# Biases of q and k as one-row matmuls into PSUM, one VectorE instruction per feature map, and a carry slot in the scan of the states

## The chip, the cores and the metric

The kernel runs on 8 NeuronCores of one Trainium2 chip (two dies of four cores). Each core computes one half of the output of one of four sequences; the cores don't exchange data. The time is that of the slowest core, in microseconds on the device. Engine names in the profile: PE is TensorE's matmuls, PEld its weight loads, DVE is VectorE, ACT is ScalarE, POOL is GpSimd, SP is the engine that issues the loads and stores.

## The reference, cut to what matters

The program is a stack: a cumulative attention block with layer norms, a small linear layer with signs as weights, four layers of causal linear attention with an MLP, and a mixture of eight experts. The change touches the attention of the four layers. Per layer l, with 16 heads of 8 features:

```
q = x @ Wq[l] + bq[l]        k = x @ Wk[l] + bk[l]        v = x @ Wv[l] + bv[l]
f(t) = elu(t) + 1            # = max(t + 1, min(exp(t), 1))
KVcum, Kcum = exclusive sums over the chunks of f(k)^T v and f(k)
out = (f(q) KVcum + tril(f(q) f(k)^T) v) / (f(q) Kcum + tril-row-sums + 1e-6)
x = LN(x + out @ Wo[l] + bo[l]);  x = LN(x + gelu(x @ W1 + b1) @ W2 + b2)
```

All data are fp32. A matmul of fp32 shows in the trace as two passes, each with its own weight load.

## The kernel before

A core holds one sequence of 512 tokens, as two groups of T = 256 tokens. The four layers are run as UNITS = 8 units, unit u being layer u // 2 and group u % 2; group 1 needs the state that group 0 leaves. Inside a unit the tokens are cut into NC = 8 chunks of C = 32. Each engine has its own instruction list, written out by hand, in program order; semaphores are the only link between the lists. A loop over u on each engine interleaves the attention of unit u with the MLP of unit u - 1. The projections of unit u wait for xT of its group, which norm2_to_features of unit u - 2 gives (ScalarE, L786).

What the steps of a unit are, by engine:

- TensorE: project_keys (L393), project_values (L403), project_queries (L399), five keep_clock (L329: multiplications of the identity whose result nobody reads), keys_to_tokens (L318), norm1_to_features of the unit before (L480), states (L420), mlp_up (L491), scores (L433), denominators (L439), mlp_down (L501), scores again, attend_before (L452: the state times the queries), attend_within (L462), one keep_clock, norm2_to_features (L510), output (L471).
- ScalarE: exp of the keys (L742) and of the queries (L746) with the bias as a column, the layer norms' rsqrt by Ln and Exp (L664, L666), copies out of PSUM, spread_queries (L761), gelu (L766).
- VectorE: residual_sum1 (L1051) with its statistics, bias_values (v_tm, L999), keys_map (k_min L985, kT L987), norm1 (z, L886), queries_map (q_min L992, qT L994), sum_keys (k_sum, L1012), three keys_g (L1006), prefix_states (kv L1018, in group 1 the addition of the other group's last state L1024, then the scan L1027), eight spread_last_values (L285), mask_scores (L1034), residual_sum2 (L1063), norm2 (L886), divide (attT, L1045).
- GpSimd: residual1 (two instructions, L1316 and L1320, released by z), the fourth keys_g (L1293), qk_sum (L1311), eight copies of values (L285), residual2 (L1326, L1330).

The scores wait for all four keys_g, for the spread queries and for kv, whose source lies in the same PSUM banks. Unit 1 differs: its keys are projected inside unit 0, between the second scores and attend_before, and its queries behind attend_within. Ahead of the loop stand the first blocks (part0), with VectorE working on L955 and L957 (w_sign) between the norms and the first cumulative sum, and GpSimd clearing tiles by memset (L1273, L1274). SP's list loads x, cols0, w0, x, then cols_l, w_qkv, rows_l and the rest. k_ps (bank 1) takes the projected keys and later their transposes, q_ps shares bank 0 with the denominators.

The two lines of a map, before:

```
dve.tensor_scalar(k_min[:, :], k_exp[:, :], 1.0, None, ALU.min).then_inc(s_km, 1)
dve.wait_ge(s_km, u + 1)
dve.scalar_tensor_tensor(out=kT[:, u % 2], in0=k_ps, scalar=bias_one[:, layer(u), 1:2],
                         in1=k_min[:, :], op0=ALU.add, op1=ALU.max).then_inc(s_k, 1)
```

Of the kernel before, what the change touches and what calls it, by code (L numbers as in the profile page):

```python
# [14 lines left out]
T = S // G  # L15
NT = T // 128
L = 4
# [21 lines left out]
def build(nc, a, out):  # L39
# [6 lines left out]
    with ctx:  # L46
# [11 lines left out]
        same_g_wide = sb("same_g_wide", [128, C, NC])  # L58
        scan_keep = sb("scan_keep", [128, C, NC])
        of_head = sb("of_head", [128, HEADS])  # L60
# [16 lines left out]
        cols_l = sb("cols_l", [128, L, 6 + NF])  # L77
        bias_one = sb("bias_one", [128, L, 2])
        rows_l = sb("rows_l", [128, L, 7, 128])
# [24 lines left out]
        k_exp = sb("k_exp", [128, T])  # L104
        q_min = sb("q_min", [128, T])
        k_min = sb("k_min", [128, T])
        qT = sb("qT", [128, 2, T])
# [6 lines left out]
        probs = sb("probs", [128, 2, NC, 128])  # L114
        kv = sb("kv", [128, 2, C, NC])
        state = sb("state", [128, 2, C, NC])
        k_sum = sb("k_sum", [128, 2, T])
# [94 lines left out]
        def over_tiles(row):  # L212
# [6 lines left out]
        ld_r0 = sem("ld_r0")  # L219
        ld_a = sem("ld_a")  # L220
        ld_o = sem("ld_o")
        ld_1 = sem("ld_1")
# [22 lines left out]
                             "pe_z1T", "pe_h", "pe_y2", "pe_z2T"))  # L245
        s_qe, s_ke, s_qm, s_km, s_q, s_k, s_v, s_vg, s_vd, s_kg, s_kp, s_qj, s_ktm = (
            sem(n) for n in ("s_qe", "s_ke", "s_qm", "s_km", "s_q", "s_k", "s_v", "s_vg", "s_vd", "s_kg",
                             "s_kp", "s_qj", "s_ktm"))
# [39 lines left out]
        def _(sp):  # L288

            x_v = a["x"].rearrange("(g t p) d -> g p t d", p=128, t=NT)  # L290
            for g in range(G):
                sp.dma_start(x_in[:, g], x_v[g]).then_inc(ld_x[g], 16)
                if g == 0:
                    sp.dma_start(cols0[:, :], a["cols0"]).then_inc(ld_c0, 16)
                    sp.dma_start(w0[:, :, :], a["w0"].rearrange("n i o -> i n o")).then_inc(ld_w0, 16)
            sp.dma_start(cols_l[:, :, :], a["cols_l"].rearrange("l i n -> i l n")).then_inc(ld_a, 16)
            sp.dma_start(w_qkv[:, :, :, :], a["w_qkv"].rearrange("l n i o -> i l n o")).then_inc(ld_a, 16)
# [17 lines left out]
        def _(pe):  # L315
# [69 lines left out]


            def project_keys(u):
                if u == 0:
                    pe.wait_ge(ld_a, 48)
                pe.wait_ge(s_xT, u + 1)  # L390
                if u:
                    pe.wait_ge(s_ktm, u)
                pe.matmul(k_ps, w_qkv[:, layer(u), 1, :], xT[:, group(u)], start=True, stop=True).then_inc(pe_k, 1)  # L393

            def project_queries(u):
                if u:
                    pe.wait_ge(s_q, u)
                    pe.wait_ge(s_ld, u)
                pe.matmul(q_ps, w_qkv[:, layer(u), 0, :], xT[:, group(u)], start=True, stop=True).then_inc(pe_q, 1)  # L399

# [41 lines left out]
            def attend_before(u):  # L442

                pe.wait_ge(s_st, u + 1)
                if u:
                    pe.wait_ge(s_y1, u)
                first = 1 if group(u) == 0 else 0
                for n in range(first, NC):
                    for j in range(4):
                        q = slice(32 * j, 32 * j + 32)  # L450
                        before = state[q, u % 2, :, n - 1] if n else state[q, (u - 1) % 2, :, NC - 1]
                        pe.matmul(o_ps[q, n * C:(n + 1) * C], before, qT[q, u % 2, n * C:(n + 1) * C],  # L452
                                  start=(n == first), stop=False, skip_group_check=True)
# [121 lines left out]

            pe.wait_ge(c_zero, 4)
            for u in range(UNITS + 1):
                if u < UNITS:
                    if u != 1:
                        project_keys(u)  # L580
                    project_values(u)
                    if u != 1:
                        project_queries(u)
                        keep_clock(5)
                if u == 0:
# [29 lines left out]
                if u < UNITS:  # L615
                    scores(u, 1)
                    if u == 0:
                        project_keys(1)
                    attend_before(u)
                    attend_within(u)  # L620
                    if u == 0:
                        project_queries(1)
                    keep_clock(1)
                if u and u - 1 < UNITS - G:
                    norm2_to_features(u - 1)
                if u < UNITS:
                    output(u)

            tokens_to_features(0)
# [30 lines left out]
        def _(act):  # L660
# [77 lines left out]
            def exp_keys(u):  # L738
                if u == 0:
                    act.wait_ge(ld_a, 48)  # L740
                act.wait_ge(pe_k, u + 1)
                act.activation(k_exp[:, :], k_ps, ACT.Exp, bias=cols_l[:, layer(u), 1:2]).then_inc(s_ke, 1)  # L742

            def exp_queries(u):
                act.wait_ge(pe_q, u + 1)
                act.activation(q_exp[:, :], q_ps, ACT.Exp, bias=cols_l[:, layer(u), 0:1]).then_inc(s_qe, 1)  # L746

# [40 lines left out]

            act.wait_ge(c_zero, 4)
            for u in range(UNITS + 1):  # L790
# [84 lines left out]
        def _(dve):  # L875
# [78 lines left out]
            dve.wait_ge(ld_w0, 16)  # L954
            dve.tensor_scalar(w0_sign[:, :], w0[:, 3, :], 0.0, 2.0, ALU.is_ge, ALU.mult).then_inc(v_sgn, 1)  # L955
            dve.wait_ge(v_sgn, 1)
            dve.tensor_scalar(w0_sign[:, :], w0_sign[:, :], -1.0, None, ALU.add).then_inc(v_sgn, 1)  # L957
# [18 lines left out]

            dve.wait_ge(ld_a, 48)
            dve.tensor_scalar(bias_one[:, :, :], cols_l[:, :, 0:2], 1.0, None, ALU.add).then_inc(v_one, 1)

            def keys_map(u):  # L980

                if u == 0:
                    dve.wait_ge(v_one, 1)
                dve.wait_ge(s_ke, u + 1)
                dve.tensor_scalar(k_min[:, :], k_exp[:, :], 1.0, None, ALU.min).then_inc(s_km, 1)  # L985
                dve.wait_ge(s_km, u + 1)
                dve.scalar_tensor_tensor(out=kT[:, u % 2], in0=k_ps, scalar=bias_one[:, layer(u), 1:2],  # L987
                                         in1=k_min[:, :], op0=ALU.add, op1=ALU.max).then_inc(s_k, 1)

            def queries_map(u):  # L990
                dve.wait_ge(s_qe, u + 1)
                dve.tensor_scalar(q_min[:, :], q_exp[:, :], 1.0, None, ALU.min).then_inc(s_qm, 1)  # L992
                dve.wait_ge(s_qm, u + 1)
                dve.scalar_tensor_tensor(out=qT[:, u % 2], in0=q_ps, scalar=bias_one[:, layer(u), 0:1],  # L994
                                         in1=q_min[:, :], op0=ALU.add, op1=ALU.max).then_inc(s_q, 1)

# [12 lines left out]
            def sum_keys(u):  # L1009
                p = u % 2  # L1010
                first = group(u) == 0
                dve.tensor_tensor_scan(k_sum[:, p], one_row, kT[:, p], 0.0 if first else k_sum[:, 1 - p, T - 1:T],  # L1012
                                       ALU.mult, ALU.add).then_inc(s_ks, 1)

            def prefix_states(u):
                p = u % 2
                dve.wait_ge(pe_kv, u + 1)
                dve.tensor_tensor(kv[:, p].rearrange("p c (t r) -> p c t r", t=NT),  # L1018
                                  kv_ps.rearrange("p r (t c) -> p c t r", t=NT),
# [3 lines left out]
                if group(u):  # L1023
                    dve.tensor_tensor(kv[:, p, :, 0:1], kv[:, p, :, 0:1], state[:, 1 - p, :, NC - 1:NC], ALU.add)\  # L1024
                        .then_inc(s_kc, 1)
                    dve.wait_ge(s_kc, layer(u) + 1)
# [80 lines left out]

            dve.wait_ge(c_zero, 4)
            for u in range(UNITS + 1):
# [127 lines left out]
        def _(pool):  # L1237
# [4 lines left out]
            pool.memset(att_eps[:, :], ATT_EPS).then_inc(c_set, 1)  # L1242
            pool.wait_ge(c_set, 4)
            pool.affine_select(out=ident[:, :], in_=ones[:, :], compare_op=ALU.is_equal, fill=0.0, base=0,  # L1244
# [27 lines left out]
            for p in range(2):  # L1272
                pool.memset(queries_j[:, p], 0.0).then_inc(c_zero, 1)  # L1273
                pool.memset(values_g[:, p], 0.0).then_inc(c_zero, 1)  # L1274
            pool.memset(gate_t[:, :, :, :], 0.0).then_inc(c_zero, 1)
            pool.wait_ge(c_zero, 5)

# [18 lines left out]
            def spread_first_values(u):  # L1296
# [6 lines left out]
                for k in range(8):  # L1303
                    if k:
                        pool.wait_ge(s_vg, 8 * u + k)
                    spread_values(pool, u, k // 4, k % 4).then_inc(s_vg, 1)

            def weigh_key_sums(u):
# [37 lines left out]

            for u in range(UNITS):
                if u == 1:
                    spread_last_keys(u)
# [93 lines left out]
```

## Time and profile before

| what | value |
|---|---|
| median of three runs | 190.93 us (190.82 to 190.95) |
| the profiled execution | 190.28 us |
| its span, slowest core (core 4) | 188.5 us (the cores: 185.6 to 188.5) |
| PE, DVE, ACT, POOL busy | 166.9, 146.1, 107.3, 74.4 us |
| mean granted clock, core 4 | 0.946 of 2.4 GHz |

The span runs from the first to the last instruction of a core; the execution's own time has 1.8 us more around it. Busy time is a sum over very different stages: up to about 28 us stand the first blocks, then units 0 and 1, from 57 to 140 us the repeating units 2 to 7, and behind them the experts. The granted clock is a share of 2.4 GHz; it has two levels, 0.50 (1.2 GHz) and 1.00.

### The profile page before, as it was taken

The page shows a single profiled execution, that of the slowest core. Times are in us where ns is not written, and L with a number is a line of the kernel's source. Part 1 is how long each engine was busy: PE and PEld are TensorE (multiplying, and loading weights), DVE is VectorE, ACT ScalarE, POOL GpSimd, SP SyncE. Part 2 cuts the span into 40 slices and gives each one's busy share as a digit, 9 for nine tenths or more (in the row PEclk, how much of TensorE's full clock was granted, in tenths as well). Part 3 has the DMA queues.
Part 4 walks back from the last instruction along what each step waited for, and adds up shares of the span by engine and source line. Part 5 has one row for each costly group of instructions (what it writes and reads, how often), then busy time and mean ns, then how long its engine had stood idle before and what let it go on. Part 6 is the DMA issues. An engine that isn't in the chain of part 4 may idle for free.

```text
span 188.5 us, 6118 instructions; the slowest of 8 cores (185.6 to 188.5 us)
## 1 busy us (share of the span) xinstructions
PE 166.9 (89%) x2494; PEld 148.2 (79%) x2494; DVE 146.1 (78%) x458; ACT 107.3 (57%) x234; POOL 74.4 (39%) x169
## 2 busy tenths in 40 slices
PE   6486858699799899899899899899899999999992
PEld 6355538588798798798798798788788899999982
DVE  1388757989677987988988979979987373899954
ACT  3254343424954965956956956956936546552452
POOL 7960001751863813813814823833704334100020
PEclk9957558879999999999999999999999999999999
DMA  3999873995000000000000000000000000000000
GB/s 77 219 252 161 256 241 72 362 311 166 5 3 0 3 3 2 3 3 3 0 3 3 0 7 2 3 5 0 5 3 0 3 0 0 2 3 0 0 3 28
DMA packets 7852, 10.45 MB, mean 55 GB/s; under 512 B 1168, under 2 KB 4624, under 8 KB 7696
## 3 DMA queue, kind: packets, MB, share of 16 engines
q1 hardware_dynamic: 7824, 10.06, 19.9%
q8 instruction: 20, 0.33, 0.7%
q14 instruction: 8, 0.07, 0.1%
HBM read 9.93 MB, written 0.13 MB: 53 GB/s over the span
## 4 chain that ended last, share of the span: by engine, by line
PE 50%; DVE 33%; ACT 7%; issue 3%; DMA 3%; POOL 1%; SPq 1%; DVEq 0%; ACTq 0%
PE bank L433 8%; DVE keys_g L1006 7%; PE bank L501 7%; PE bank L550 6%; PE bank L543 5%; PE bank L452 4%; DMA x_in<-in_x 3%; PE bank L393 3%; PE bank L329 3%; PE bank L462 3%; DVE bn L878 3%; DVE k_sum L1012 2%; DVE z L886 2%; PE bank L403 2%; PE bank L439 2%
## 5 line engine op out<-in xcount | busy, mean ns | idle before, releaser
L329 PE MATMUL bank<-ident 128*128 128x128 f32 x172 | 26.8, 301 | 1.5 <-POOL ident L1244 1.5
L329 PEld LDWEIGHTS bank<-ident 128*128 128x128 f32 x172 | 24.5, 211 | 2.4 <-POOL ident L1244 1.5
L433 PEld LDWEIGHTS bank<-queries_j,keys_g 128*128 128x128 f32 x128 | 17.0, 205 | 6.3 <-DVE keys_g L1006 5.3
L433 PE MATMUL bank<-queries_j,keys_g 128*128 128x128 f32 x128 | 18.7, 293 | 3.6 <-DVE kv L1018 3.0
L285 POOL COPY values_g<-v_tm 32x64 f32<-32x64 f32 x64 | 17.4, 272 | 5.2 <-POOL qk_sum L1311 1.7
L664 ACT ACTIVATE lv<-mv,ln_eps 128x2 f32<-128x2 f32 (+1 forms) x24 | 7.1, 295 | 18.7 <-DVE mv L881 17.7
L1316 POOL TENSOR_TENSOR res<-z,rows_l 128x256 f32<-128x256 f32 x8 | 6.4, 802 | 28.3 <-DVE z L886 28.3
L851 ACT ACTIVATE hidden<-bank 128x512 f32<-128x512 f32 x16 | 9.5, 597 | 14.0 <-PE bank L543 14.0
L285 DVE COPY values_g<-v_tm 32x64 f32<-32x64 f32 x64 | 15.6, 244 | 2.0
L550 PE MATMUL bank<-we,hidden 128*128 128x128 f32 x128 | 17.1, 277 | 0.0
L543 PE MATMUL bank<-ownT,we 128*128 128x128 f32 x128 | 16.7, 276 | 0.0
L501 PEld LDWEIGHTS bank<-w,hidden 128*128 128x128 f32 x128 | 15.5, 192 | 0.9 <-ACT hidden L766 0.6
L501 PE MATMUL bank<-w,hidden 128*128 128x128 f32 x128 | 15.8, 276 | 0.2 <-ACT hidden L766 0.2
L491 PE MATMUL bank<-x1T,w 128*128 128x256 f32 x64 | 16.0, 392 | 0.0
L550 PEld LDWEIGHTS bank<-we,hidden 128*128 128x128 f32 x128 | 15.6, 192 | 0.0
L543 PEld LDWEIGHTS bank<-ownT,we 128*128 128x128 f32 x128 | 15.4, 192 | 0.0
L1006 DVE TENSOR_SCALAR keys_g<-kT,same_g 128x256 f32<-128x256 f32 x24 | 14.0, 637 | 0.0
L761 ACT ACTIVATE queries_j<-qT 32x256 f32<-32x256 f32 x32 | 13.1, 410 | 0.6
L491 PEld LDWEIGHTS bank<-x1T,w 128*128 128x128 f32 x64 | 11.5, 189 | 1.7 <-ACT x1T L750 0.2
L766 ACT ACTIVATE hidden<-bank,cols_l 128x256 f32<-128x256 f32 x32 | 12.7, 473 | 0.1
L1293 POOL TENSOR_SCALAR keys_g<-kT,same_g 128x256 f32<-128x256 f32 x8 | 4.0, 506 | 21.2 <-DVE kT L987 21.2
L1326 POOL TENSOR_TENSOR res<-z,rows_l 128x256 f32<-128x256 f32 x6 | 4.4, 726 | 19.3 <-DVE z L886 19.3
(190 smaller groups left out, 371.4 us busy)
## 6 DMA issues: line engine op xcount, KB each, us to landing
we<-in_we SPq DMA_DIRECT2D x1, 2048.0 KB, 13.8
rows_l<-in_rows_l SPq DMA_DIRECT2D x1, 1792.0 KB, 14.4
w<-in_w SPq DMA_DIRECT2D x1, 1024.0 KB, 17.7
w_qkv<-in_w_qkv SPq DMA_DIRECT2D x1, 768.0 KB, 7.5
x_in<-in_x SPq DMA_DIRECT2D x2, 128.0 KB, 4.1
w<-in_w SPq DMA_DIRECT2D x1, 256.0 KB, 5.9
w_o<-in_w_o SPq DMA_DIRECT2D x1, 256.0 KB, 15.3
rows<-in_rows SPq DMA_DIRECT2D x1, 192.0 KB, 12.6
```

Source lines behind the costliest of these rows:

```text
L285: return eng.tensor_copy(dst[:, :, r, :, g, :], src[:, :, :, g, :])
L329: pe.matmul(banks[bank][:, 0:128], ident[:, :], ident[:, :], start=True, stop=True)
L433: mm = pe.matmul(s_ps[i][:, k * 128:(k + 1) * 128], keys_g[:, u % 2, n, :, :], queries_j[:, u % 2, n, :, :], start=True, stop=True)
L452: pe.matmul(o_ps[q, n * C:(n + 1) * C], before, qT[q, u % 2, n * C:(n + 1) * C], start=(n == first), stop=False, skip_group_check=True)
L491: mm = pe.matmul(h_ps[f], w_1[:, layer(u), f * 128:(f + 1) * 128], x1T[:, u % 2], start=True, stop=True)
L501: mm = pe.matmul(y2_ps[:, t * 128:(t + 1) * 128], hidden[:, u % 2, f, t * 128:(t + 1) * 128], w_2[:, layer(u), f, :], start=(f == 0 and t ...
L543: mm = pe.matmul(u_ps[i % 3][:, f * 128:(f + 1) * 128], we_1[:, e, f * 128:(f + 1) * 128], ownT[:, g, :], start=True, stop=True)
L550: mm = pe.matmul(y_ps(i), h_e[:, i % 4, f * 128:(f + 1) * 128], we_2[:, i % E, f, :], start=(f == 0), stop=(f == NF - 1))
L761: act.activation(queries_j[q, u % 2, :, j, :], qT[q, u % 2].rearrange("p (n c) -> p n c", c=C), ACT.Copy).then_inc(s_qj, 1)
L766: act.activation(hidden[:, u % 2, f], h_ps[f], ACT.Gelu, bias=cols_l[:, layer(u), 6 + f:7 + f])\
L851: act.activation(h_e[:, i % 4, :], u_ps[i % 3][:, :], ACT.Gelu).then_inc(a_u, 1)
L1006: dve.tensor_scalar(keys_g[:, u % 2, :, g, :], kT[:, u % 2].rearrange("p (n c) -> p n c", c=C), same_g[:, g:g + 1], None, ALU.mult).then_i ...
```

## The change

The bias of q and of k, plus one, is added on TensorE: a matmul with one row of weights (rows_qk, 1 x 128) and one row of ones (1 x 256) opens the accumulation in k_ps or q_ps, and the projection goes on top of it. PSUM then holds t + 1, ScalarE takes exp with -1 as its bias, and a map is one instruction on VectorE: the larger of PSUM and min(exp, 1). The two bias matmuls of units 2 to 7 are issued behind the output matmuls of the unit before; those of unit 0 ahead of the loop, behind the wait for the first xT; those of unit 1 in front of its keys inside unit 0. keep_clock behind the queries goes from five to three, but not in unit 0. The rows come by a load of their own, after the second x, and VectorE adds one to them between L955 and L957; the addition to bias_one (L978) goes away. The kv and state tiles get a ninth slot per column: slot 0 holds the state that enters the unit, zero for group 0, copied by GpSimd for group 1 (carry_states), and the scan runs over 9 x 32 columns instead of 8 x 32; the addition L1024 goes away. attend_before reads slot n. GpSimd sets two more constants at its start and clears the slot.

```diff
-        scan_keep = sb("scan_keep", [128, C, NC])
+        scan_keep = sb("scan_keep", [128, C, NC + 1])
...
+            sp.dma_start(rows_qk[:, :, :, :], a["rows_qk"].unsqueeze(0)).then_inc(ld_b, 16)
             sp.dma_start(cols_l[:, :, :], a["cols_l"].rearrange("l i n -> i l n")).then_inc(ld_a, 16)
...
+            def bias_keys(u):
+                if u == 0:
+                    pe.wait_ge(v_one, 1)
+                    pe.wait_ge(s_xT, 1)
+                else:
+                    pe.wait_ge(s_ktm, u)
+                pe.matmul(k_ps, rows_qk[:, layer(u), 1, :], ones_row[:, :], start=True, stop=False)
+
             def project_keys(u):
                 if u == 0:
                     pe.wait_ge(ld_a, 48)
                 pe.wait_ge(s_xT, u + 1)
-                if u:
-                    pe.wait_ge(s_ktm, u)
-                pe.matmul(k_ps, w_qkv[:, layer(u), 1, :], xT[:, group(u)], start=True, stop=True).then_inc(pe_k, 1)
-
-            def project_queries(u):
+                pe.matmul(k_ps, w_qkv[:, layer(u), 1, :], xT[:, group(u)], start=False, stop=True).then_inc(pe_k, 1)
+
+            def bias_queries(u):
                 if u:
                     pe.wait_ge(s_q, u)
                     pe.wait_ge(s_ld, u)
-                pe.matmul(q_ps, w_qkv[:, layer(u), 0, :], xT[:, group(u)], start=True, stop=True).then_inc(pe_q, 1)
+                pe.matmul(q_ps, rows_qk[:, layer(u), 0, :], ones_row[:, :], start=True, stop=False)
+
+            def project_queries(u):
+                pe.matmul(q_ps, w_qkv[:, layer(u), 0, :], xT[:, group(u)], start=False, stop=True).then_inc(pe_q, 1)
...
-                        before = state[q, u % 2, :, n - 1] if n else state[q, (u - 1) % 2, :, NC - 1]
-                        pe.matmul(o_ps[q, n * C:(n + 1) * C], before, qT[q, u % 2, n * C:(n + 1) * C],
+                        pe.matmul(o_ps[q, n * C:(n + 1) * C], state[q, u % 2, :, n], qT[q, u % 2, n * C:(n + 1) * C],
...
-            pe.wait_ge(c_zero, 4)
+            pe.wait_ge(c_zero, 5)
+            bias_keys(0)
+            bias_queries(0)
             for u in range(UNITS + 1):
...
-                        keep_clock(5)
+                        keep_clock(3 if u else 5)
...
                     if u == 0:
+                        bias_keys(1)
+                        bias_queries(1)
                         project_keys(1)
...
                 if u < UNITS:
                     output(u)
+                if 1 <= u < UNITS - 1:
+                    bias_keys(u + 1)
+                    bias_queries(u + 1)
...
-                act.activation(k_exp[:, :], k_ps, ACT.Exp, bias=cols_l[:, layer(u), 1:2]).then_inc(s_ke, 1)
+                act.activation(k_exp[:, :], k_ps, ACT.Exp, bias=minus_one[:, 0:1]).then_inc(s_ke, 1)
...
+            dve.wait_ge(ld_b, 16)
+            dve.tensor_scalar(rows_qk[:, :, :, :], rows_qk[:, :, :, :], 1.0, None, ALU.add).then_inc(v_one, 1)
             dve.wait_ge(v_sgn, 1)
...
-                dve.tensor_scalar(k_min[:, :], k_exp[:, :], 1.0, None, ALU.min).then_inc(s_km, 1)
-                dve.wait_ge(s_km, u + 1)
-                dve.scalar_tensor_tensor(out=kT[:, u % 2], in0=k_ps, scalar=bias_one[:, layer(u), 1:2],
-                                         in1=k_min[:, :], op0=ALU.add, op1=ALU.max).then_inc(s_k, 1)
+                dve.scalar_tensor_tensor(out=kT[:, u % 2], in0=k_exp[:, :], scalar=1.0, in1=k_ps, op0=ALU.min,
+                                         op1=ALU.max).then_inc(s_k, 1)
...
             def sum_keys(u):
...
+                dve.wait_ge(s_k, u + 1)
...
                 if group(u):
-                    dve.tensor_tensor(kv[:, p, :, 0:1], kv[:, p, :, 0:1], state[:, 1 - p, :, NC - 1:NC], ALU.add)\
-                        .then_inc(s_kc, 1)
                     dve.wait_ge(s_kc, layer(u) + 1)
...
+            pool.memset(minus_one[:, :], -1.0).then_inc(c_set, 1)
+            pool.memset(ones_row[:, :], 1.0).then_inc(c_set, 1)
...
+            pool.memset(kv[:, 0, :, 0:1], 0.0).then_inc(c_zero, 1)
...
+            def carry_states(u):
+
+                pool.wait_ge(s_st, u)
+                pool.tensor_copy(kv[:, 1, :, 0:1], state[:, 0, :, NC:NC + 1]).then_inc(s_kc, 1)
...
             for u in range(UNITS):
+                if group(u):
+                    carry_states(u)
```

The map of the queries and their exp change in the same way as those of the keys.

## Rows read from the trace of the kernel before

**Rows 1.** Busy us, unit 5: stretch, PE, PEld, DVE, ACT, POOL, clock, DMA.

```profile
98.70:112.60 13.90, 13.15 (x266) 11.65 (x265) 12.31 (x37) 9.82 (x21) 6.46 (x15) 1.00 0.01 2
```

**Rows 2.** Chain of waits through unit 5: start us, us, what.

```profile
99.42 0.70 PE bank L393 x2
...
100.59 0.42 DVE v_tm L999
101.02 0.21 DVE k_min L985
...
101.25 0.48 DVE kT L987
...
102.25 0.21 DVE q_min L992
...
102.49 0.48 DVE qT L994
...
103.63 1.89 DVE keys_g L1006 x3
...
106.00 1.13 PE bank L433 x8
```

**Rows 3.** Timeline of TensorE, unit 5: start, us, line, operation, count.

```profile
98.97 0.39 PE L471 MATMUL bank<-w_o,attT 128*128 128x128 f32 x2
...
100.39 0.60 PE L399 MATMUL bank<-xT,w_qkv 128*128 128x256 f32 x2
100.83 1.28 PE L329 MATMUL bank<-ident 128*128 128x128 f32 x10
```

**Rows 4.** Timelines: GpSimd in unit 5, then VectorE in unit 1.

```profile
102.33 0.73 POOL L1316 TENSOR_TENSOR res<-z,rows_l 128x256 f32<-128x256 f32 x1 [2.65 <-DVE z L886]
...
104.61 0.75 POOL L1311 TENSOR_TENSOR qk_sum<-qT,k_sum 128x256 f32<-128x256 f32 x1
...
42.83 0.87 DVE L1006 TENSOR_SCALAR keys_g<-kT,same_g 128x256 f32<-128x256 f32 x3
```

**Rows 5.** Groups of VectorE by line and form: count; busy us, mean ns; idle.

```profile
L985 DVE TENSOR_SCALAR k_min<-k_exp 128x256 f32<-128x256 f32 x8 | 2.3, 284 | 0.0
...
L1024 DVE TENSOR_TENSOR kv<-kv,state 128x32 f32<-128x32 f32 x4 | 1.0, 256 | 0.1
...
L1192 DVE TENSOR_SCALAR qT<-k_sum,least 32x512 f32<-32x512 f32 x1 | 0.5, 468 | 0.0
```

**Rows 6.** Timelines of the start: VectorE, GpSimd, SP.

```profile
11.27 0.93 DVE L957 TENSOR_SCALAR w_sign<-w_sign 128x128 f32<-128x128 f32 x1
12.55 0.69 DVE L910 TENSOR_TENSOR_SCAN probs<-ones,probs 128x256 f32<-128x256 f32 x1 [0.34 <-ACT probs L686]
...
11.11 1.02 POOL L1274 MEMSET values_g<- 128x1024 f32 x1
...
3.86 4.04 SPq L298 DMA_DIRECT2D rows_l<-in_rows_l  x1
```

**Rows 7.** DMA issues: KB each, us from issue to landing.

```profile
rows_l<-in_rows_l SPq DMA_DIRECT2D x1, 1792.0 KB, 14.4
...
cols_l<-in_cols_l SPq DMA_DIRECT2D x1, 20.0 KB, 5.4
```

**Rows 8.** Timelines around unit 0 projections: TensorE, then VectorE.

```profile
27.88 1.06 PE L393 MATMUL bank<-xT,w_qkv 128*128 128x256 f32 x2
28.74 1.06 PE L403 MATMUL bank<-w_qkv,xT 128*128 128x128 f32 x4
...
29.91 0.42 DVE L999 TENSOR_TENSOR v_tm<-bank,rows_l 128x256 f32<-128x256 f32 x1 [0.81 <-PE bank L403]
```

**Rows 9.** Busy times, one microsecond of the same stretch.

```profile
29.00:30.00 1.00, 1.00 (x6) 0.97 (x6) 0.20 (x3) 0.47 (x1) 0.00 (x0) 0.65 0.04 7
```

**Rows 10.** Timelines around unit 1's projections: TensorE, then VectorE.

```profile
40.16 0.60 PE L393 MATMUL bank<-xT,w_qkv 128*128 128x256 f32 x2
...
44.35 0.41 DVE L1051 TENSOR_TENSOR y<-bank,res 128x256 f32<-128x256 f32 x1
```

More of the change, by code:

```diff
@@ L77, in build @@
         cols_l = sb("cols_l", [128, L, 6 + NF])
-        bias_one = sb("bias_one", [128, L, 2])
+        rows_qk = sb("rows_qk", [1, L, 2, 128])
+        ones_row = sb("ones_row", [1, T])
+        minus_one = sb("minus_one", [128, 1])
         rows_l = sb("rows_l", [128, L, 7, 128])
@@ L104, in build @@
         k_exp = sb("k_exp", [128, T])
-        q_min = sb("q_min", [128, T])
-        k_min = sb("k_min", [128, T])
         qT = sb("qT", [128, 2, T])
@@ L114, in build @@
         probs = sb("probs", [128, 2, NC, 128])
-        kv = sb("kv", [128, 2, C, NC])
-        state = sb("state", [128, 2, C, NC])
+        kv = sb("kv", [128, 2, C, NC + 1])
+        state = sb("state", [128, 2, C, NC + 1])
         k_sum = sb("k_sum", [128, 2, T])
@@ L220, in build @@
         ld_a = sem("ld_a")
+        ld_b = sem("ld_b")
         ld_o = sem("ld_o")
@@ L245, in build @@
                              "pe_z1T", "pe_h", "pe_y2", "pe_z2T"))
-        s_qe, s_ke, s_qm, s_km, s_q, s_k, s_v, s_vg, s_vd, s_kg, s_kp, s_qj, s_ktm = (
-            sem(n) for n in ("s_qe", "s_ke", "s_qm", "s_km", "s_q", "s_k", "s_v", "s_vg", "s_vd", "s_kg",
+        s_qe, s_ke, s_q, s_k, s_v, s_vg, s_vd, s_kg, s_kp, s_qj, s_ktm = (
+            sem(n) for n in ("s_qe", "s_ke", "s_q", "s_k", "s_v", "s_vg", "s_vd", "s_kg",
                              "s_kp", "s_qj", "s_ktm"))
@@ L741, in exp_keys @@
                 act.wait_ge(pe_k, u + 1)
-                act.activation(k_exp[:, :], k_ps, ACT.Exp, bias=cols_l[:, layer(u), 1:2]).then_inc(s_ke, 1)
+                act.activation(k_exp[:, :], k_ps, ACT.Exp, bias=minus_one[:, 0:1]).then_inc(s_ke, 1)
             def exp_queries(u):
                 act.wait_ge(pe_q, u + 1)
-                act.activation(q_exp[:, :], q_ps, ACT.Exp, bias=cols_l[:, layer(u), 0:1]).then_inc(s_qe, 1)
+                act.activation(q_exp[:, :], q_ps, ACT.Exp, bias=minus_one[:, 0:1]).then_inc(s_qe, 1)
             def norm1_to_features(u):
@@ L787, in norm2_to_features @@
                                scale=cols_l[:, layer(u), 4:5]).then_inc(s_xT, 1)
-            act.wait_ge(c_zero, 4)
+            act.wait_ge(c_zero, 5)
             for u in range(UNITS + 1):
@@ L974, in _ @@
             clip(1)
-            dve.wait_ge(ld_a, 48)
-            dve.tensor_scalar(bias_one[:, :, :], cols_l[:, :, 0:2], 1.0, None, ALU.add).then_inc(v_one, 1)
             def keys_map(u):
                 if u == 0:
-                    dve.wait_ge(v_one, 1)
+                    dve.wait_ge(ld_a, 48)
                 dve.wait_ge(s_ke, u + 1)
-                dve.tensor_scalar(k_min[:, :], k_exp[:, :], 1.0, None, ALU.min).then_inc(s_km, 1)
-                dve.wait_ge(s_km, u + 1)
-                dve.scalar_tensor_tensor(out=kT[:, u % 2], in0=k_ps, scalar=bias_one[:, layer(u), 1:2],
-                                         in1=k_min[:, :], op0=ALU.add, op1=ALU.max).then_inc(s_k, 1)
+                dve.scalar_tensor_tensor(out=kT[:, u % 2], in0=k_exp[:, :], scalar=1.0, in1=k_ps, op0=ALU.min,
+                                         op1=ALU.max).then_inc(s_k, 1)
             def queries_map(u):
                 dve.wait_ge(s_qe, u + 1)
[L992 to L995, printed above, removed]
+                dve.scalar_tensor_tensor(out=qT[:, u % 2], in0=q_exp[:, :], scalar=1.0, in1=q_ps, op0=ALU.min,
+                                         op1=ALU.max).then_inc(s_q, 1)
             def bias_values(u):
@@ L1017, in prefix_states @@
                 dve.wait_ge(pe_kv, u + 1)
-                dve.tensor_tensor(kv[:, p].rearrange("p c (t r) -> p c t r", t=NT),
+                dve.tensor_tensor(kv[:, p, :, 1:].rearrange("p c (t r) -> p c t r", t=NT),
                                   kv_ps.rearrange("p r (t c) -> p c t r", t=NT),
@@ L1106, in final_norm @@
                 normalise(x3[:, g], y3[:, g], mv0[:, g], rs0[:, g], f_rs, f_z, n + 2)
-            dve.wait_ge(c_zero, 4)
+            dve.wait_ge(c_zero, 5)
             for u in range(UNITS + 1):
@@ L1242, in _ @@
             pool.memset(att_eps[:, :], ATT_EPS).then_inc(c_set, 1)
-            pool.wait_ge(c_set, 4)
+            pool.memset(minus_one[:, :], -1.0).then_inc(c_set, 1)
+            pool.memset(ones_row[:, :], 1.0).then_inc(c_set, 1)
+            pool.wait_ge(c_set, 6)
             pool.affine_select(out=ident[:, :], in_=ones[:, :], compare_op=ALU.is_equal, fill=0.0, base=0,
@@ L1274, in _ @@
                 pool.memset(values_g[:, p], 0.0).then_inc(c_zero, 1)
+            pool.memset(kv[:, 0, :, 0:1], 0.0).then_inc(c_zero, 1)
             pool.memset(gate_t[:, :, :, :], 0.0).then_inc(c_zero, 1)
-            pool.wait_ge(c_zero, 5)
+            pool.wait_ge(c_zero, 6)
             def sum_rows(k):
@@ L1416 @@
         "rows0": np.stack([at["bo"][0], at["gf"], at["bef"]]),
+        "rows_qk": np.stack([at["bq"], at["bk"]], axis=1),
         "w_qkv": np.stack([at["Wq"], at["Wk"], at["Wv"]], axis=1),
```

## The prediction

> **What bounds the kernel now.** I read the busy times by unit first, then the chain of waits, then the timelines of single engines at the four places that the edit touches. The window of one unit shows TensorE busy for 13.15 of 13.9 us at a granted clock of 1.00, the upper of its two levels [rows 1]; that says little, since part of it is matmuls whose only purpose is to hold the clock. The chain is the view that counts. Units 2 to 7 repeat one pattern, about 13.8 us each; unit 5 stands for the six [rows 2]. The reader should see an alternation: TensorE projects keys and values once xT is there, then everything is VectorE in one row (v_tm, k_min, kT, two z, q_min, qT, k_sum, three keys_g, kv) until TensorE starts the scores at 106.00. From there TensorE runs without a gap until the transposes that yield the next xT. So a delay of the projections is a delay of VectorE's row, and a delay of the scores is a delay of the unit. Three things sit close to that chain and I looked at each: when TensorE is free before xT [rows 3], what GpSimd does under the keys_g [rows 4], and what the start and the first two units look like [rows 6 to 10].
>
> **Units 2 to 7, the price.** The bias matmuls of a unit stand in TensorE's queue behind the previous unit's output matmuls and ahead of its projections. A matmul here is two passes; a pass over 256 columns at full clock takes 0.22 us (the query projection's two start at 100.39, the next work at 100.83) [rows 3]. The trace has no matmul with a single row. The nearest are these full-height ones of the same 256 columns, so I take their price, 4 passes or 0.85 to 0.88 us a unit; the other bound is nothing. The Trainium skill (TensorE: Matmul & The Clock Gate, "Why this matters for your kernels") says that a lone matmul with few rows takes as long as one with 128; by it the price is the full one, and no row of this trace shows it.
>
> What is there to hide it? The last output pair starts at 98.97, a pass each 0.11 us, so TensorE is free at 99.19; xT lets the projection start at 99.42 [rows 2, 3]. The cover is 0.23 us. The bias ends near 99.19 + 0.85 = 100.04, so the keys start 0.62 us late. Behind the pair they run back to back: keys and values took 0.97 us before (99.42 to 100.39) and are worth 4 x 0.22 = 0.88, so the values, and with them v_tm, come about 0.52 us late. VectorE is no cushion: the chain comes to v_tm (100.59) straight from the value projections. The waits themselves (on the key transposes' eviction, on q and on the denominators of the unit before) have long been met when that queue position is reached.
>
> **The same units, the gain.** Dropping k_min brings kT forward by 0.23 us (101.02 to 101.25), dropping q_min brings qT forward by 0.24 (102.25 to 102.49) [rows 2]. The fused instruction reads one PSUM and one SBUF operand as its predecessor did, so I price it alike, 0.48. On VectorE's order alone the scores would therefore start 0.52 - 0.23 - 0.24 = 0.05 us late. But the second saving meets GpSimd. When z is done (102.25) GpSimd starts four instructions in a row: two for the residual, one keys_g, one qk_sum, ending at 105.36 [rows 4]. VectorE's three keys_g take 0.87 us together where GpSimd is idle (unit 1) and 1.89 us here, and the third ends at 105.52, 0.16 us after GpSimd's last [rows 2, 4]. That reads as VectorE being let through between GpSimd's instructions; then the end of the keys_g hangs on z, not on qT. The Trainium skill (SBUF — State Buffer, "SBUF: two separate sides") describes a port pair of the two engines that one instruction holds to its end while the other is blocked; by it the 0.24 us of q_min are lost, and the trace agrees with it in the 0.16 us. So I count only what moves z: 0.52 - 0.23 = +0.29 us a unit, 6 x 0.29 = **+1.74 us**. keep_clock cut from five to three gives back only time in which TensorE would wait for kT: kT comes near 102.03, the shorter run ends near 102.0.
>
> The state edit is off the path. The removed addition (0.26 us, four times) [rows 5] and the scan with one ninth more columns come after kv, when the scores are already released; VectorE then works on spreads and masks that TensorE reaches later. The copy goes to GpSimd at the head of odd units, where it idles 2.65 us before the residual [rows 4], and its input is one unit old: nothing. If that cover were gone, it would cost one small GpSimd instruction, some 0.2 us, in each odd unit.
>
> **The start.** VectorE gets one instruction over 1,024 elements of one partition between the two w_sign instructions. From 256 elements in 0.284 us (k_min) and 512 in 0.468 [rows 5], 1,024 cost about 0.84 (an estimate). VectorE has 0.34 us idle ahead of the first scan at 12.55 [rows 6], and this scan heads the chain of the first block. Alone that is +0.5. But w_sign, 128 elements, took 0.93 us and ended when GpSimd's memset did (12.20 and 12.13) [rows 6], so the new one may wait for another memset of 1 us; on the other side two small memsets ahead shift GpSimd's clearing by some 0.3 us, which may shorten the wait of z just before. I take **+0.4**, between -0.1 and +1.0. The rows travel in one more transfer, some 0.5 us of SP's queue, ahead of cols_l. That one is issued before 3.86 and lands 5.4 us later, so by 9.3 [rows 6, 7]; VectorE asks for the new one at about 11.2. The later loads move by 0.5 us; rows_l, landed 14.4 us after 3.86, is first needed with the keys at 27.88. GpSimd's new memsets end within a microsecond of its old ones, their readers come with the same keys.
>
> **Unit 0.** Its bias pair needs xT of the first group, so it goes between the last block matmul and the keys, at 27.88. A pair of passes takes 0.86 us there (27.88 to 28.74) [rows 8]: TensorE runs at the lower of its two levels, 1.2 GHz, and the mean grant of 0.65 between 29 and 30 puts the rise to 2.4 GHz at about 29.7 [rows 9]. The four bias passes fill the slow stretch and the projections run at the upper level behind them: v_tm moves from 29.91 to about 30.66. VectorE saves 0.47 there, but its next step waits for the ffn transposes, which stand behind the queries and five keep_clock matmuls: **+0.75**, between +0.3 and +1.0.
>
> **Unit 1's projections** are inside unit 0, between its second scores and its inner products. TensorE runs there without a gap, the keys from 40.16 [rows 10]; the pair adds 0.85, and the output of unit 0 with it. VectorE, which held y back until 44.35, saves q_min: 0.85 - 0.24 = **+0.6**, between +0.2 and +0.85 (unit 1 itself then waits on ScalarE and TensorE, as before).
>
> **Sum:** 0.4 + 0.75 + 0.6 + 1.74 = +3.5 us. The profiled execution took 190.28 us (188.5 of span, 1.8 around it) and would take 193.8; the median of the runs lies 0.65 above it, so the forecast for a median is 190.93 + 3.5 = **194.4 us**, with a range of its own of 193.2 to 195.4 from the bounds of the start and of units 0 and 1.
>
> **Rivals.** *VectorE's order decides, not GpSimd.* If the keys_g slip in ahead of GpSimd when q_min is gone, a unit loses 0.05 and not 0.29: 6 x 0.05 + 1.75 = +2.05, **193.0**. For it: it takes only another order of arrival. Against: z releases GpSimd before VectorE reaches the scan, in the old order and the new.
> *A one-row matmul costs half.* With 0.11 us a pass the pair ends at 99.63, v_tm moves by 0.1, z by -0.13: six units give -0.8, the start +0.4, units 0 and 1 some +0.5: **191.0**, no change. Nothing in the rows speaks for half.
> *The pair is hidden: faster.* The same mechanism further on. With a pass at 0.06 us the pair fits in the 0.23 us before xT; z then moves by the whole -0.23, six units -1.4, units 0 and 1 -0.7, the start +0.4: **189.2**. It decides from about 0.1 us a pass downwards. Against: all passes of 256 columns in the trace cost 0.22 at full clock, and output and xT would have to be 0.6 us apart, not 0.23.
> *The clock falls.* Less keep_clock, and one-row passes in its place. A stretch like that of unit 0's scores, some 3.5 us at the lower level, costs 1.7 us; in six units +10, above **204**. Against: at the upper level TensorE is busy 13.15 of 13.9 us [rows 1], and the pair adds work.
>
> **How the numbers follow.** Chances: forecast 0.62, VectorE's order 0.16, half price 0.07, hidden 0.07, clock 0.04, something between none and these 0.04. 0.2% (0.4 us) is about what a measurement here can tell from no change. Faster is the hidden pair with a part of the half price, 0.09; same the rest of that, 0.06; slower 0.85. The range must take in the forecast with its bounds and VectorE's order with its own, and leaves out the others: 191.7 to 195.8.
>
> **What would show it.** After: the keys' first pass 0.8 us or more behind the last output pass, starting 0.5 to 0.6 us after xT; an idle of about 0.5 us on VectorE ahead of v_tm, where there was none; kT right behind v_tm and 0.3 us later against xT; z to scores unchanged at 3.75 us; units 14.1 us long. A bias pass clearly below 0.2 us would refute the price; scores that start earlier after z, the lock; a granted clock below 1.00 after 45 us would point to the fourth rival. The forecast fails most simply if xT, not the pair, still ends last at the keys.

## The result and the profile after

The changed kernel is slower: 1.027 times the kernel before (95% interval 1.024 to 1.031), that is 190.92 us against some 196.1, +5.2 us. The forecast had the sign and the place, but +3.5 us; 196.1 lies just above its range. In two of the four executions of the changed kernel, the profiled one (199.26 us) among them, a single core took some 4 us longer than the others, in the profiled one with TensorE mostly at its lower clock through unit 0; why isn't shown, the ratio is made without those two, and the rows below are of core 4 (span 193.1 us), not of that core (core 0).

Where the time went, by the medians over the eight cores of the two profiled executions, cut at the first v_tm of each unit:

| stretch | before, us | after, us | difference | forecast |
|---|---|---|---|---|
| second x landed, to the first scan | 4.28 | 4.08 | -0.2 | +0.4 |
| first scan to v_tm of unit 0 | 17.21 | 19.57 | +2.36 | +0.75 |
| v_tm of unit 0 to that of unit 1 | 15.49 | 15.73 | +0.24 | +0.6 |
| v_tm of unit 1 to that of unit 2 | 13.69 | 14.62 | +0.93 | units 2 to 7 together |
| five periods, units 2 to 7 | 5 x 13.84 | 5 x 14.37 | +2.65 | +1.74 |
| v_tm of unit 7 to its attT | 11.54 | 11.17 | -0.37 | |

The last three rows are units 2 to 7: +3.2 us. They differ among themselves because the first holds the pair of unit 2 but no gain (in unit 1 TensorE starts the scores without a wait in both kernels, so an earlier z brings nothing there), and the last holds the gain of unit 7 but no pair. All rows together give +5.6 us for a middle core; the +5.2 is of the slowest core of each execution. The chain of waits through unit 5 answers to [rows 2] (start us, us, what):

```profile
100.69 0.59 PE bank L481 x4
101.28 0.62 PE bank L395 x2
101.91 0.43 PE bank L407 x2
102.34 0.63 PE bank L401 x2
102.97 0.46 PE bank L414 x4
...
103.45 0.42 DVE v_tm L1011
103.88 0.33 DVE kT L1001
104.20 0.52 DVE z L903 x2
104.72 0.33 DVE qT L1006
105.05 0.99 DVE k_sum L1025
...
108.44 1.13 PE bank L444 x8
```

Lines have moved: L481 is output, L395 and L407 are the two bias matmuls, L401 the keys, L414 the values. The chain no longer comes from xT: it runs on TensorE from output through the pair into the keys, as forecast. v_tm to z is shorter, z to scores (104.72 to 108.44) is 3.72 us against 3.75. The same stretch on TensorE and on its weight loads (PEld) shows what the pair costs, against [rows 3]. A change of height is here a step from matmuls of 128 rows to matmuls of one row, or back:

```profile
100.57 0.71 PE L481 MATMUL bank<-w_o,attT 128*128 128x128 f32 x4
101.22 0.69 PE L395 MATMUL bank<-ones_row,rows_qk 1*128 1x256 f32 x2
101.75 0.59 PE L407 MATMUL bank<-ones_row,rows_qk 1*128 1x256 f32 x2
102.27 0.70 PE L401 MATMUL bank<-xT,w_qkv 128*128 128x256 f32 x2
102.81 0.61 PE L414 MATMUL bank<-w_qkv,xT 128*128 128x128 f32 x4
```

```profile
101.21 0.29 PEld L395 LDWEIGHTS bank<-ones_row,rows_qk 1*128 1x128 f32 x2
101.54 0.40 PEld L407 LDWEIGHTS bank<-ones_row,rows_qk 1*128 1x128 f32 x2
102.27 0.30 PEld L401 LDWEIGHTS bank<-xT,w_qkv 128*128 128x128 f32 x2 [0.33 <-issue]
```

Output's last pass starts at 101.01; at 0.11 us a pass the next could start at 101.12. The first one-row weight load comes only at 101.21, and the first pass takes 0.32 us before the second can start (101.22 to 101.54); the other three follow 0.22 us apart, as priced. The same happens on the way back: the keys' weight load waits until 102.27 though xT was there at 101.29, and their first pass takes 0.32 us again. Each change of height costs about 0.19 us, two of them 0.37. The keys start 0.98 us behind xT; before, it was 0.05. So they are 0.92 us late where 0.62 had been worked out, and v_tm, which waits for the values, is as late. Before, then after:

```profile
98.80 0.56 ACT L786 ACTIVATE xT<-bank,cols_l 128x256 f32<-128x256 f32 x1 [1.49 <-PE bank L510]
```

```profile
100.73 0.56 ACT L803 ACTIVATE xT<-bank,cols_l 128x256 f32<-128x256 f32 x1 [1.50 <-PE bank L520]
...
103.45 0.42 DVE L1011 TENSOR_TENSOR v_tm<-bank,rows_l 128x256 f32<-128x256 f32 x1 [0.97 <-PE bank L414]
```

Unit 0 is where the clock shows. Busy times in two stretches around its projections (stretch, us, PE, PEld, DVE, ACT, POOL, granted clock, DMA share, GB/s), first core 4 of the kernel before, whose TensorE had started at 25.64, then core 4 of the changed one, started at 23.33:

```profile
28.00:30.00 2.00, 2.00 (x9) 1.79 (x8) 0.47 (x3) 1.04 (x2) 0.00 (x0) 0.57 0.14 39
30.00:32.00 2.00, 1.80 (x16) 1.54 (x14) 1.93 (x6) 0.64 (x2) 0.48 (x1) 1.00 0.33 59
```

```profile
28.00:30.00 2.00, 2.00 (x7) 1.74 (x7) 0.11 (x1) 0.47 (x1) 0.00 (x0) 0.50 0.96 317
30.00:32.00 2.00, 2.00 (x10) 1.91 (x9) 1.06 (x3) 0.47 (x1) 0.48 (x1) 0.50 1.00 382
32.00:34.00 2.00, 1.53 (x71) 1.29 (x71) 1.17 (x6) 0.39 (x2) 0.00 (x0) 0.96 1.04 386
```

Before, TensorE reaches 2.4 GHz about 4 us after it takes up work (3.3 to 4.6 over the cores); after, 7.8 to 10.3 us, though it is busy almost without a gap. The pair, the projections and most of keep_clock run at 1.2 GHz.

### The profile page after: what moved, and what is told of

The parts are those of the page before. It is cut to its first block, busy times and chain, and to the rows that moved or that the text cites. A ratio compares the mean times of both kernels' runs of the same rounds, so it can differ in the third digit from the quotient of the medians.

```text
span 197.5 us, 6120 instructions; the slowest of 8 cores (192.1 to 197.5 us)
## 1 busy us (share of the span) xinstructions
PE 177.1 (90%) x2502; PEld 153.6 (78%) x2502; DVE 143.4 (73%) x438; ACT 107.6 (54%) x234; POOL 75.8 (38%) x176
## 4 chain that ended last, share of the span: by engine, by line
PE 60%; DVE 29%; ACT 5%; issue 3%; POOL 2%; ACTq 0%; POOLq 0%
PE bank L444 8%; PE bank L511 6%; PE bank L331 6%; PE bank L560 6%; DVE keys_g L1018 5%; PE bank L553 5%; PE bank L462 4%; DVE k_sum L1025 3%; PE bank L401 3%; PE bank L395 3%; PE bank L472 3%; PE bank L481 3%; DVE bn L895 2%; PE bank L407 2%; DVE z L903 2%
## 5 line engine op out<-in xcount | busy, mean ns | idle before, releaser
L331 PE MATMUL bank<-ident 128*128 128x128 f32 x148 | 25.1, 313 | 1.8 <-POOL ident L1257 1.8
L331 PEld LDWEIGHTS bank<-ident 128*128 128x128 f32 x148 | 22.9, 223 | 2.8 <-POOL ident L1257 1.8
L444 PE MATMUL bank<-queries_j,keys_g 128*128 128x128 f32 x128 | 19.2, 298 | 4.0 <-DVE kv L1031 3.4
L1335 POOL TENSOR_TENSOR res<-z,rows_l 128x256 f32<-128x256 f32 x8 | 6.4, 801 | 32.5 <-DVE z L903 32.5
L286 DVE COPY values_g<-v_tm 32x64 f32<-32x64 f32 x64 | 15.8, 246 | 2.0
L511 PE MATMUL bank<-w,hidden 128*128 128x128 f32 x128 | 15.8, 276 | 0.2 <-ACT hidden L783 0.2
L1018 DVE TENSOR_SCALAR keys_g<-kT,same_g 128x256 f32<-128x256 f32 x24 | 14.1, 640 | 0.0
L759 ACT ACTIVATE k_exp<-bank,minus_one 128x256 f32<-128x256 f32 x8 | 3.8, 473 | 16.9 <-PE bank L401 16.9
## 6 DMA issues: line engine op xcount, KB each, us to landing
rows<-in_rows SPq DMA_DIRECT2D x1, 192.0 KB, 16.5
```

The costliest lines, as they stand in the source:

```text
L286: return eng.tensor_copy(dst[:, :, r, :, g, :], src[:, :, :, g, :])
L331: pe.matmul(banks[bank][:, 0:128], ident[:, :], ident[:, :], start=True, stop=True)
L444: mm = pe.matmul(s_ps[i][:, k * 128:(k + 1) * 128], keys_g[:, u % 2, n, :, :], queries_j[:, u % 2, n, :, :], start=True, stop=True)
L511: mm = pe.matmul(y2_ps[:, t * 128:(t + 1) * 128], hidden[:, u % 2, f, t * 128:(t + 1) * 128], w_2[:, layer(u), f, :], start=(f == 0 and t ...
L1018: dve.tensor_scalar(keys_g[:, u % 2, :, g, :], kT[:, u % 2].rearrange("p (n c) -> p n c", c=C), same_g[:, g:g + 1], None, ALU.mult).then_i ...
```

## The experiments

**One row or the place?** The bias matmuls with 128 rows.

```diff
-        rows_qk = sb("rows_qk", [1, L, 2, 128])
-        ones_row = sb("ones_row", [1, T])
+        rows_qk = sb("rows_qk", [128, L, 2, 128])
+        ones_row = sb("ones_row", [128, T])
...
-            sp.dma_start(rows_qk[:, :, :, :], a["rows_qk"].unsqueeze(0)).then_inc(ld_b, 16)
+            sp.dma_start(rows_qk[:, :, :, :], a["rows_qk"].unsqueeze(0).broadcast_to([128, L, 2, 128])).then_inc(ld_b, 16)
...
-            pool.memset(ones_row[:, :], 1.0).then_inc(c_set, 1)
+            pool.memset(ones_row[:, :], 1.0 / 128).then_inc(c_set, 1)
```

> The bias matmuls get 128 rows: the bias rows lie in every partition, the row of ones becomes 128 rows of 1/128. Theory A (height): a change between matmuls of one row and of 128 rows costs about 0.19 us each way, 0.37 us a unit, because the weight load no longer runs under the matmul before it, and one-row matmuls don't bring the clock up. Then the period of units 2 to 7 falls from 14.37 to about 14.0 us, the clock in unit 0 rises some 4 us after TensorE's work begins instead of 8.5, from the first scan to the first v_tm it takes about 18.2 instead of 19.6 us, and the ratio to the kernel before is about 1.010. Theory B (place): the extra lies in the pair's place in the queue or in adding onto an open PSUM group, whatever the height: period 14.37, 19.6 us to v_tm, ratio 1.027.

Measured: period 13.98 us, ratio 1.0135 (1.0098 to 1.0172), 18.5 us from the first scan to v_tm; the clock rises 3.2 to 6.6 us after TensorE takes up work. Unit 5 of core 4, TensorE:

```profile
98.30 0.71 PE L481 MATMUL bank<-w_o,attT 128*128 128x128 f32 x4
98.84 0.60 PE L395 MATMUL bank<-ones_row,rows_qk 128*128 128x256 f32 x2
99.28 0.59 PE L407 MATMUL bank<-ones_row,rows_qk 128*128 128x256 f32 x2
99.71 0.59 PE L401 MATMUL bank<-xT,w_qkv 128*128 128x256 f32 x2
100.14 0.61 PE L414 MATMUL bank<-w_qkv,xT 128*128 128x128 f32 x4
```

```profile
99.50 0.41 PEld L401 LDWEIGHTS bank<-xT,w_qkv 128*128 128x128 f32 x2
```

The keys' first weight load comes at 99.50, while the pair's last pass runs (L407, up to 99.87). Same places, same number of passes, and now the pair, the keys and the values start 0.43 or 0.44 us apart. v_tm comes 0.54 us later against xT than in the kernel before (medians of units 2 to 7), nearly the 0.52 that the forecast had worked out from full-height passes. Height is what cost 0.39 us a unit, and about 1.1 us in unit 0; theory B falls.

**Is it the row or the strip?** The same with 32 in place of 128.

> The same with 32 rows. Theory A with the strip of 32 rows as the unit of the array: the change costs what it costs with one row, period 14.37 us; if the clock follows the number of rows at work, its rise in unit 0 stays late (8 us or a little less). Theory A with the count of rows: a period between 14.0 and 14.37. Theory B: no change from one row in either.

Measured: period 14.37 us, rise of the clock 7.3 to 10.3 us after the start, 19.7 us to v_tm: no different from one row. (It ran once, at 200.66 us, and the total isn't used.) So the price doesn't follow the count of rows: 32 cost what one costs. The Trainium skill (TensorE: Matmul & The Clock Gate, "Part 3: Packing small matmuls — row/col tiling") says that a weight load runs under a matmul in flight only when their row groups differ. The load at 101.21, which comes behind the full-height matmul before it, would fit that; but between matmuls of full height, which share all rows, the loads here do run under the matmul before, as the keys' loads of the 128-row run do, and there the measurement decides. Why a change of height leaves the load uncovered stays open.

**What is the rest worth?** The pair left out, and with it the bias of q and k and the one, so that this kernel computes something else.

```diff
-                pe.matmul(k_ps, rows_qk[:, layer(u), 1, :], ones_row[:, :], start=True, stop=False)
...
-                pe.matmul(q_ps, rows_qk[:, layer(u), 0, :], ones_row[:, :], start=True, stop=False)
...
```

> Both bias matmuls are left out (their waits stay), so q and k lack their bias and the one; all else is as in the changed kernel. This prices the rest of the change. If z is what gates the scores, the period falls to 13.83 - 0.38 = 13.45 us, 0.38 being what lies between v_tm and z less than before in the changed kernel's trace; from the first scan to the first v_tm it takes 17.2 us as before; total about 6 x 0.38 = 2.3 us less than the kernel before, ratio 0.988. Rival: the other engines give VectorE's saving back elsewhere, period 13.7 to 13.83, ratio 0.995 to 1.0.

Measured: period 13.50 us, 17.3 us to v_tm, ratio 0.987 (0.981 to 0.993). So the fused maps, with the shorter keep_clock, give 0.34 us a unit (the state part gives nothing, see below), the 128-row pair costs 13.98 - 13.50 = 0.48, the changes of height another 0.39.

**Does GpSimd or VectorE's order end the keys_g?** A minimum for q put back.

```diff
...
-                dve.scalar_tensor_tensor(out=qT[:, u % 2], in0=q_exp[:, :], scalar=1.0, in1=q_ps, op0=ALU.min,
+                dve.tensor_scalar(q_min[:, :], q_exp[:, :], 1.0, None, ALU.min).then_inc(s_qm, 1)
+                dve.wait_ge(s_qm, u + 1)
+                dve.scalar_tensor_tensor(out=qT[:, u % 2], in0=q_min[:, :], scalar=1.0, in1=q_ps, op0=ALU.min,
                                          op1=ALU.max).then_inc(s_q, 1)
```

> The changed kernel with a separate minimum for q put back (one more VectorE instruction of 0.28 us between z and qT, as before). Theory lock (GpSimd's four instructions, released by z, let the keys_g end): the period stays 14.37 us, ratio to the kernel before 1.027 as without it. Rival (VectorE's order decides): the period grows by 0.24 to 14.61 us, six times, ratio 1.035.

Measured: period 14.37 us as without q_min, and not 14.61; the ratio, 1.029 (1.021 to 1.037), would fit both theories. Chain of core 0 in unit 5:

```profile
105.62 0.52 DVE z L905 x2
106.13 0.21 DVE q_min L1008
...
106.37 0.42 DVE qT L1010
106.79 0.67 DVE k_sum L1029
...
109.85 1.13 PE bank L446 x8
```

The scan k_sum ends 1.32 us behind z with q_min and 1.32 without it (104.72 to 106.04): in the changed kernel the scan takes 0.99 us and not 0.67, because it starts under GpSimd's first residual instruction:

```profile
104.80 0.72 POOL L1335 TENSOR_TENSOR res<-z,rows_l 128x256 f32<-128x256 f32 x1 [3.00 <-DVE z L903]
105.67 0.92 POOL L1339 TENSOR_TENSOR res<-res,shift 128x256 f32<-128x256 f32 x1
```

It ends 0.52 us behind that one (105.52 to 106.04), which reads as waiting for it. The saving of q_min is lost to GpSimd whole.

**Two changes of height, or four?** The pair pulled apart.

```diff
                         project_keys(u)
+                    if u > 1:
+                        bias_queries(u)
                     project_values(u)
...
                     bias_keys(u + 1)
-                    bias_queries(u + 1)
```

> The changed kernel with its one-row pair pulled apart in units 2 to 7: the bias of q goes between the keys and the values, so that a unit has four changes of height and not two, at the same number of passes. Theory A (each change costs 0.19 us): the values come 0.37 us later, the period grows from 14.38 to about 14.75 us. Rival (the pair costs a fixed sum, however it stands): 14.38.

Measured (one execution, 197.94 us): period 14.77 us, +0.40 for two more changes. Unit 5 of core 4; each of the three steps is 0.62 or 0.63 and not 0.43:

```profile
102.80 0.69 PE L395 MATMUL bank<-ones_row,rows_qk 1*128 1x256 f32 x2
103.42 0.70 PE L401 MATMUL bank<-xT,w_qkv 128*128 128x256 f32 x2
104.05 0.69 PE L407 MATMUL bank<-ones_row,rows_qk 1*128 1x256 f32 x2
104.68 0.71 PE L414 MATMUL bank<-w_qkv,xT 128*128 128x128 f32 x4
```

**The state part alone**, on the kernel before (its edits are the lines on kv, state, scan_keep and carry_states in the diff above).

> The kernel before with the state part alone: the ninth slot, the copy on GpSimd, no addition on VectorE. Forecast theory: off the path, period 13.84 us and ratio 1.000 as before. Rival: VectorE's shorter odd units show at the end of a unit: period of odd units 0.1 to 0.2 us less, ratio 0.997.

Measured: period 13.85 us, ratio 0.9975 (0.9941 to 1.0009). The ratio alone would fit the rival too, but the odd units take as long as before (13.93 us for the longer of the two alternating periods in both kernels): nothing, as forecast.

**A version that keeps the gain.** Only k's bias, 128 rows high, behind the states; q and the state as before, keep_clock three as in the changed kernel.

```diff
...
+            def bias_keys(u):
+                if u == 0:
+                    pe.wait_ge(v_row, 1)
+                else:
+                    pe.wait_ge(s_ktm, u)
+                return pe.matmul(k_ps, rows_k[:, layer(u), :], ones_all[:, :], start=True, stop=False)
...
             ffn_to_tokens(0)
+            bias_keys(0)
             norm_to_features(3, 5).then_inc(p_x1, 1)
...
+                if u + 1 < UNITS:
+                    mm = bias_keys(u + 1)
                 mm.then_inc(pe_kv, 1)
```

> The kernel before with the one part of the change that pays: the bias of k alone goes into PSUM, by a matmul of 128 rows, issued right behind the states of the unit before, where TensorE would wait some 0.5 us for kv, so that it stands under cover and not between output and keys; the map of the keys is fused, that of the queries and the state are as before, keep_clock is three as in the changed kernel; unit 0's bias goes into a stretch in which TensorE waits for VectorE. Theory A: keys start at xT as before, z comes 0.3 to 0.4 us earlier, the scores with it: period of units 2 to 7 about 13.5 us (13.84 before), total 2 to 2.3 us less than the kernel before, ratio 0.988. Rival: the 0.43 us of the matmul delay mlp_up and through it the scores: period 13.7 to 13.9, ratio 0.995 to 1.0.

Measured: ratio 0.981 (0.977 to 0.986), so faster, though the interval leaves open whether by 2% (medians 189.05 and 191.58 us); period 13.47 us. TensorE of core 1 in unit 5:

```profile
102.64 0.70 PE L341 MATMUL bank<-ones_all,rows_k 128*128 128x256 f32 x2
103.18 1.89 PE L504 MATMUL bank<-x1T,w 128*128 128x256 f32 x8
105.22 1.02 PE L446 MATMUL bank<-queries_j,keys_g 128*128 128x128 f32 x7 [0.15 <-DVE kv L1032]
```

The wait for kv ahead of the scores, 0.52 us in this unit before, is 0.15 now: the matmul stands in it. Unit 0's comes while TensorE waits for VectorE. From the first scan to v_tm it takes 16.5 us, 0.7 less than before, and that goes with the clock: on six cores it was already at 1.00 for a while from between 22.1 and 24.7 us, and these took 16.0 to 16.6; the two others took 17.3, as before. From v_tm of unit 1 to that of unit 2 it takes 14.1 us, 0.4 more than before: TensorE has no wait ahead of the scores of unit 1, so the 0.43 us of the matmul count there. On three cores it takes 15.8, as their clock fell to 0.50 at 46 to 47.5 us.

## Why the prediction was wrong

By its steps, in its order:

- **The chain and the place of the pair**: right. The chain goes from output through the pair into the keys, v_tm waits for the values (0.97 us), the waits of the pair on the unit before cost nothing.
- **"So I take their price, 4 passes or 0.85 to 0.88 us a unit" and "they run back to back"**: this step failed. The pass costs 0.22 us as taken, but the nearest rows were a stream of equal height and could not show what a change of height does. Two changes cost 0.37 to 0.39 us a unit by the trace and by the 128-row run, and two more cost as much again. v_tm came 0.92 us late, not 0.52; with 128 rows it is 0.54.
- **The gain**: undersized. v_tm to z shrank by 0.39 us, not 0.23: besides k_min, the fused instruction takes 0.41 us against 0.48 and follows v_tm closely, with no result of a minimum to wait for. Together: 0.92 - 0.39 = 0.53 from the parts, 0.53 measured, against +0.29. The two errors have opposite signs and partly cancel, which is luck; what is left, six times 0.24, makes units 2 to 7 1.4 us dearer than forecast.
- **GpSimd ends the keys_g**: right, by the run with q_min put back; the rival of VectorE's order is out.
- **Unit 0, "rises at about 29.7 ... the projections run at the upper level behind them"**: failed, by 1.6 us, more than the six units together. The rise was taken as given; with the narrow pair it comes 7.8 to 10.3 us after the start. The pair then costs 2.0 us (25.71 to 27.71 on core 4) and what follows it runs at half speed: +2.36, not +0.75. With 128 rows it is +1.3, without the pair 0.1. That the height puts off the rise is shown by the 128-row run; how, isn't. The fourth rival named one-row passes and the clock, but looked for a fall in units 2 to 7, where the clock stayed at 1.00.
- **Unit 1**: +0.24 and not +0.6. On core 4 the scores of unit 0 now run at the upper level (37.35 to 39.73; before, at 0.50 from 36.5 to 40), since the clock that rose late had not fallen again: part of unit 0's loss comes back. On the two cores of the kernel before whose clock didn't fall there (3 and 5) the stretch took 15.2 us, and against these it is +0.5, near the forecast. That is read from the traces, not tried.
- **The start**: -0.2, 0.1 below its lower end, but within what the cores differ among themselves (3.5 to 4.6 us before). The instruction on the rows took 1.5 us; the two w_sign around it took 0.2 to 0.3 us on all cores but one, and no longer about 1.0 as on most before. That reads as one wait for GpSimd's memsets in place of two; no run tests it.
- **State slot, copy, extra load**: right; the slot and the copy have no effect by their own run, and no wait for the extra load shows in the trace.

Open: from the last attT to the end five of eight cores took 49.7 us and not 48.7, as all did before, with the clock falling over the last experts. It happens on four cores of the version with k's bias alone, on three without the pair, on one each with 128 and 32 rows, and on none with q_min put back or the pair pulled apart; I don't put it down to the change.

## What to carry to other kernels

Price a matmul by its neighbours as well as by its own size: here a few rows between full-height ones cost a weight load that nothing covered, each way, so give such a matmul all 128 rows (replicated, with the factor in the other operand) or keep the narrow ones together. Put added TensorE work where TensorE waits, not between the last thing it has to do and the input it waits for. Before counting a saved VectorE instruction, look whether its successors end with an instruction of another engine. Count a gain only in the units where an engine waits for it: in unit 1, where TensorE didn't wait, the shorter maps gave nothing.

## What the runs showed of the hardware

- A change between 128 rows and 1 or 32 rows costs about 0.19 us on top of the pass, in either direction, at the upper clock; at 256 columns a pass costs 0.22 us at 1 and at 128 rows.
- Matmuls of 1 or 32 rows in a full TensorE queue put off the rise from 1.2 to 2.4 GHz: 7.2 to 10.4 us after the start of work over all such runs, 3.2 to 6.6 us with 128 rows in the same places.
- A VectorE scan over two SBUF operands takes 0.99 us when a GpSimd instruction is under way at its start, and 0.67 when it starts behind that instruction; its end is the same in both (1.32 us behind z).
